# TensorE column tiles of 64 in place of 32 for the work between recurrence steps

**Trace summary.** The page is one execution under the profiler, slowest core; times in us unless marked ns, Lnnn a source line. Parts: engine busy times, 40 slices in busy tenths (PEclk is TensorE's granted clock), DMA queues, the critical chain, the costliest instruction groups (busy, mean ns, idle before and its releaser), DMA issues.

```text
span 222.2 us, 25339 instructions
## 1 busy us (share of the span) xinstructions
PE 205.9 (93%) x11616; PEld 176.4 (79%) x11616; DVE 163.8 (74%) x477; ACT 131.7 (59%) x684; POOL 35.5 (16%) x93
## 2 busy tenths in 40 slices
PE   6988574699999999999999999999999999999993
PEld 6756455579797979898888888888989797979793
DVE  2874962489999898989898998989999899242100
ACT  3351431375858585767676666767675757585441
POOL 2000010012121212121211121111111211111111
PEclk9999978899999999999999999999999999999999
DMA  6999051119272836265535644483626111000000
GB/s 201 380 404 351 18 207 59 50 38 330 85 260 72 288 137 248 84 231 196 203 119 178 235 155 177 121 304 91 240 74 226 56 30 66 24 24 25 24 24 24
DMA packets 14197, 33.64 MB, mean 151 GB/s; under 512 B 1376, under 2 KB 9824, under 8 KB 12512
## 3 DMA queue, kind: packets, MB, share of 16 engines
q1 hardware_dynamic: 13440, 31.99, 41.5%
q10 hardware_dynamic: 736, 1.42, 1.7%
HBM read 29.20 MB, written 4.19 MB: 150 GB/s over the span
## 4 chain that ended last, share of the span: by engine, by line
PE 86%; DMA 6%; issue 4%; SPq 1%; POOL 0%; POOLq 0%; ACT 0%
PE psum L437 39%; PE psum L428 15%; PE psum L387 7%; PE psum L377 7%; PE psum L417 7%; PE psum L397 7%; DMA third<-in_x 6%; PE psum L407 4%; SPq L153 1%; SPq L168 0%; SPq L157 0%; POOL out_sb L231 0%; POOLq L52 0%; ACT h L328 0%; POOLq L230 0%
## 5 line engine op out<-in xcount | busy, mean ns | idle before, releaser
L437 PEld LDWEIGHTS psum<-h,Wxh_sb 128*32 128x32 f32 x8192 | 116.0, 111 | 27.0 <-ACT h L328 22.3
L328 ACT ACTIVATE h<-psum 128x16 f32<-128x16 f32 x512 | 87.8, 183 | 72.7 <-PE psum L437 62.3
L437 PE MATMUL psum<-h,Wxh_sb 128*32 128x16 f32 x8192 | 126.4, 186 | 2.9 <-issue 2.1
L686 DVE SCALAR_TENSOR_TENSOR conv_acc<-x_sb,params,conv_acc 128x256 f32<-128x256 f32 x168 | 76.3, 508 | 0.0
L428 PE MATMUL psum<-x,Wxh_sb 128*32 128x128 f32 x1056 | 49.4, 277 | 0.4 <-issue 0.2
L231 POOL TENSOR_TENSOR out_sb<-x,h 128x128 f32<-128x128 f32 x64 | 31.0, 506 | 99.7 <-ACT h L328 99.7
L654 DVE SCALAR_TENSOR_TENSOR x<-psum,params,x_sb 128x128 f32<-128x128 f32 x64 | 19.4, 345 | 18.2 <-PE psum L417 14.2
L428 PEld LDWEIGHTS psum<-x,Wxh_sb 128*32 128x32 f32 x1056 | 25.0, 110 | 1.3 <-issue 1.3
L387 PE MATMUL psum<-slots,diag 128*32 128x128 f32 x512 | 23.9, 276 | 2.2 <-issue 2.2
L417 PE MATMUL psum<-y,Wo_sb 128*32 128x128 f32 x544 | 21.8, 274 | 3.7 <-issue 3.7
L280 ACT ACTIVATE z_sq<-z_exp,shifts 128x128 f32<-128x128 f32 x64 | 24.8, 393 | 0.1
(11 more groups left out here) (54 smaller groups left out, 112.3 us busy)
## 6 DMA issues: line engine op xcount, KB each, us to landing
slots<-in_x SPq DMA_DIRECT2D x13, 1280.0 KB, 5.7
x_sb<-in_xp SPq DMA_DIRECT2D x8, 512.0 KB, 7.0
out_dram<-out_sb SPq DMA_DIRECT2D x32, 128.0 KB, 1.7
x_now<-in_xb SPq DMA_DIRECT2D x14, 256.0 KB, 2.6
early<-in_x_first SPq DMA_DIRECT2D x3, 512.0 KB, 8.6
third<-in_x SPq DMA_DIRECT2D x2, 640.0 KB, 12.1
early<-in_x_first ACTq DMA_DIRECT2D x1, 512.0 KB, 5.3
Wxh_sb<-in_Wxh ACTq DMA_DIRECT2D x1, 512.0 KB, 8.4
```

The costliest lines, as they stand in the source:

```text
L328: nc.scalar.activation(h[:, m, s, :].rearrange("p (j b) -> p j b", j=2), src, ACT.Tanh).then_inc(h_ready[m], 1)
L437: last = nc.tensor.matmul(to[q * Q:(q + 1) * Q], Wh_sb[:, k, at:at + Q], before, start=False, stop=k == 1, skip_group_check=True)
L686: ins = nc.vector.scalar_tensor_tensor(out=(conv if last else conv_acc)[:, k, :, :], in0=x_sb[:, k, :, first:first + JCOLS], scalar=params ...
```

**Starting point.**

| | before |
|---|---|
| time, median of 3 (us) | 224.01 |
| the profiled execution's own time (us) | 223.95 |
| its span (us) | 222.2 |
| PE busy | 205.9 us, 93% |
| PEld (weight loads) busy | 176.4 us, 79% |
| DVE busy | 163.8 us, 74% |
| ACT busy | 131.7 us, 59% |
| chain that ended last | PE 86%, DMA 6%, issue 4% |

**Task.**

```python
# L0: gated scan
conv = conv_b + sum(x_pad[:, k:k + L, :] * conv_w[k, 0] for k in range(K))
proj = conv @ Wp + bp                       # (.., 128)
B_t, C_t = softplus(proj[..., :N]), tanh(proj[..., N:])      # N = 64
u = x @ Ws + bs                             # (.., 64)
state = decay * state + dt * b_t * u_t      # for each t
y = c_t * state
x = x + y @ Wo + bo                         # Wo: 64 x 256
# L1: recurrence, H = 256
xW = x @ Wx + b                             # "drive"
h = tanh(h @ Wh + xW[t])                    # for each t
x = x + hs
```

**Change tried.** The drive, the outputs, u and the projections take a tile width `w`. It is 64 by default, so inside the loop these four use two column tiles of 64 where they used four of 32. The outputs and the drive ahead of the loop are called with a width of 128 (one tile). The small matmul on the convolution's bias ahead of the loop also goes from 32 to 64. The convolution, whose weights are diagonal blocks of 32, and the recurrence step stay at four tiles of 32. All sums and data are the same.

```diff
+W = 2 * Q
...
-            def project(f, k):
-
-                for c in range(TILES):
-                    at = f * N + c % 2 * Q
-                    last = nc.tensor.matmul(z_ps[c * Q:(c + 1) * Q, f * P:(f + 1) * P].rearrange("p (b t) -> p t b", b=BH),
-                                            Wps_sb[:, k, at:at + Q], conv[:, k, c // 2, :].rearrange("p (t b) -> p t b", b=BH),
+            def project(f, k, w=W):
+
+                for c in range(P // w):
+                    at = f * N + c * w % N
+                    last = nc.tensor.matmul(z_ps[c * w:(c + 1) * w, f * P:(f + 1) * P].rearrange("p (b t) -> p t b", b=BH),
+                                            Wps_sb[:, k, at:at + w],
+                                            conv[:, k, c * w // N, :].rearrange("p (t b) -> p t b", b=BH),
                                             start=k == 0, stop=k == 1, skip_group_check=True)
...
-            def inputs(src, k):
+            def inputs(src, k, w=W):
...
-            def outputs(m):
+            def outputs(m, w=W):
 
                 to = x1_ps.rearrange("p (m j n) -> p m j n", m=2, j=2)
                 for j in range(2):
-                    for c in range(TILES):
-                        at = m * P + c * Q
-                        last = nc.tensor.matmul(to[c * Q:(c + 1) * Q, m, j, :], Wo_sb[:, j, at:at + Q],
+                    for c in range(P // w):
+                        at = m * P + c * w
+                        last = nc.tensor.matmul(to[c * w:(c + 1) * w, m, j, :], Wo_sb[:, j, at:at + w],
                                                 y[:, :, :].rearrange("p t b -> p (t b)"),
                                                 start=True, stop=True, skip_group_check=True)
...
-            def drive(part, i):
+            def drive(part, i, w=W):
 
                 m, k = i // 2, i % 2
-                for q in range(TILES):
-                    at = m * P + q * Q
-                    nc.tensor.matmul(rec_ps[part][m][q * Q:(q + 1) * Q, 0:HCOLS], Wx_sb[:, k, at:at + Q],
+                for q in range(P // w):
+                    at = m * P + q * w
+                    nc.tensor.matmul(rec_ps[part][m][q * w:(q + 1) * w, 0:HCOLS], Wx_sb[:, k, at:at + w],
                                      x1[:, part, k, :], start=False, stop=False, skip_group_check=True)
...
-            outputs(0)
-            outputs(1)
+            outputs(0, P)
+            outputs(1, P)
...
             for i in range(4):
-                drive(0, i)
+                drive(0, i, P)
```

More of the change, by code:

```diff
@@ L401, in project @@
                     last.then_inc(z_ready, 1)
-            def inputs(src, k):
-                for c in range(TILES):
-                    at = 2 * N + c % 2 * Q
-                    last = nc.tensor.matmul(z_ps[c * Q:(c + 1) * Q, 2 * P:3 * P].rearrange("p (b t) -> p t b", b=BH),
-                                            Wps_sb[:, k, at:at + Q], src[:, k, c // 2, :].rearrange("p (t b) -> p t b", b=BH),
+            def inputs(src, k, w=W):
+                for c in range(P // w):
+                    at = 2 * N + c * w % N
+                    last = nc.tensor.matmul(z_ps[c * w:(c + 1) * w, 2 * P:3 * P].rearrange("p (b t) -> p t b", b=BH),
+                                            Wps_sb[:, k, at:at + w],
+                                            src[:, k, c * w // N, :].rearrange("p (t b) -> p t b", b=BH),
                                             start=k == 0, stop=k == 1, skip_group_check=True)
-            def outputs(m):
+            def outputs(m, w=W):
                 to = x1_ps.rearrange("p (m j n) -> p m j n", m=2, j=2)
                 for j in range(2):
-                    for c in range(TILES):
-                        at = m * P + c * Q
-                        last = nc.tensor.matmul(to[c * Q:(c + 1) * Q, m, j, :], Wo_sb[:, j, at:at + Q],
+                    for c in range(P // w):
+                        at = m * P + c * w
+                        last = nc.tensor.matmul(to[c * w:(c + 1) * w, m, j, :], Wo_sb[:, j, at:at + w],
                                                 y[:, :, :].rearrange("p t b -> p (t b)"),
@@ L452, in _ @@
                 for k in range(2):
-                    for c in range(TILES):
-                        w = f * N + c % 2 * Q
-                        last = nc.tensor.matmul(x1_ps[c * Q:(c + 1) * Q, f:f + 1], Wps_sb[:, k, w:w + Q],
+                    for c in range(2):
+                        last = nc.tensor.matmul(x1_ps[c * W:(c + 1) * W, f:f + 1], Wps_sb[:, k, f * N:(f + 1) * N],
                                                 params[:, V_CONVB + k:V_CONVB + k + 1], start=k == 0, stop=k == 1,
```

**Forecast.** TensorE's own order was taken to bound the loop; width switches cost 1.46 us a block, 23 us over 16 blocks, less a little for fewer waits on h: 224 + 20 = 244 us, range 221 to 266.

**After the run.** The kernel now needs 10.1% more time.

The kernel takes 246.43 us (median of 4 runs, 245.89 to 247.37) against 223.99 us before (median of 4): a ratio of 1.1006, 95% interval 1.0932 to 1.1081. It is slower by 22.4 us. An execution can fall into a slower state, as one of the kernel with 128-wide tiles in the loop did (255.52 us), and the medians leave it out. The profiled execution has a span of 245.0 us against 222.2.

What follows compares the result with a forecast made beforehand.

Steps and rivals of the forecast that it cites:

- Halving the instructions gains nothing in a piece: Loop, 11 of 16 pieces a block: two tiles of twice the width need about the same 0.45 us; no gain.
- Each change of width makes the next matmul wait for the array: At 22 width switches a block, a matmul of another width waits until the array is empty, up to a short matmul's latency.
- The rival: Follow-up runs' theory: a 64-wide matmul itself costs more; 28 us between gathered kernels, about 233 us with half taken back.
- The size of it: Each width switch in the loop: about half of the possible wait, 0.09 us, an estimate; a full wait is 0.17 us.
- the seven pieces of 16: Pieces of 16 instructions in a block: both switches lie on the path, 7 x 0.18 = 1.26 us.
- The four pieces of 8: Pieces of 8 instructions in a block: most cost hides in the wait for h, 0.05 us each, 0.2 us.
- fewer waits for h: Over the loop: a little taken off the 23 us of switch cost, leaving 20 us added to 224.
- The forecast of the other side: Loop: widths mix freely, fewer loads and issues start each step sooner; 3.5 us gained, 220 us; chance of faster 0.14.

**Why the prediction was right.**

The main cause: TensorE pays for each change of column tile width in its order of instructions, 0.10 us behind the 16-column matmuls of a step and 0.14 us behind the 128-column matmuls of a piece of other work. The change put 22 of them into every block of 16 steps, on a chain that TensorE itself bounds, and a block went from 11.58 to 13.32 us. The kernel went from 224.0 to 246.4 us; 244 had been forecast, in a range of 221 to 266.

- **Halving the instructions gains nothing in a piece.** Held. Four 32-wide tiles already ran at once, so that two of 64 stream for as long. Ahead of the loop, where 64-wide work follows 64-wide work, 8 instructions for u run 0.47 us until the projection starts, against 0.46 us for the 16 of before. With both outputs gathered in one piece, that piece took 1.02 us at 64 and 0.89 at 32; the 0.13 us between them are no more than the 0.14 that a piece half as long paid for its one change of width.
- **Each change of width makes the next matmul wait for the array.** Held. With the same 64-wide matmuls gathered in four places instead of eleven, the widths cost 0.89 us a block in place of 1.74 (256.8 us with all tiles at 32, 269.2 us with 64, in the same order). With half of the 64-wide matmuls of the large pieces taken back to 32 and as many changes of width, the time did not fall but rose to 252.6 us. The rival, that a 64-wide matmul itself costs more, had asked for 28 us between the two gathered kernels, which lie 12.4 us apart, and for 233 us with the half taken back. The Trainium skill says so too, in "TensorEngine Tiling (Array Packing)", Key Properties: changing the tiling mode drains TensorE, while going from one tile to another of the same mode does not. This case agrees as far as its traces go: there is a wait, of 0.10 to 0.14 us, at each change between tiles of 128x32 and of 128x64, and no such wait between tiles of one width. That the array runs wholly empty is not shown: by the modelled ends the next matmul still starts 0.07 us before the last one is through, where it had been 0.20. Nor is it shown how the 0.10 to 0.14 us divide between that wait and a first load that is no longer hidden.
- **The size of it.** It was put at 0.09 us a change, half of a matmul's latency; it measures 0.12 on average (0.96 us from step to step against 0.725, for two changes). In the seven pieces of 16 part of it was hidden after all: where the step ahead of it had waited for h (0.81 us from step to step by the timeline before, in three of the seven pieces), the extra is 0.15 us, in the other four 0.22 to 0.25. Together they make 1.41 us a block against a forecast of 1.26.
- **The four pieces of 8.** Their cost was put at 0.05 us each, as the wait for h would hide most of it; it is 0.08 on average, 0.33 us a block. In three of them it took 0.63 to 0.65 us from step to step and now takes 0.74 to 0.77, so that the slack in the wait for h was smaller than two changes of width. In the fourth, at the turn of a block, it took 0.75 to 0.77 us before and takes 0.75 now: there all of it was hidden.
- **Why the total still fits.** The loop cost 28 us and not 23, and about 5 us came back in its first iterations, where 3 had been taken off, and for another reason: not fewer waits for h, but idle stretches of TensorE between 22 and 50 us that summed to 8.3 us before and 3.9 after. So the hit at 244 rests in part on luck: two sizes were too low and offset each other. That TensorE's instructions are fewer (10,352 against 11,616 in the whole kernel) fits, and other traces go the same way: of idle time put down to issue between 22 and 50 us the gathered kernel has 6.6 us with tiles of 32 (11,616 instructions) and 3.3 with 64 (10,352), the one with 128-wide tiles 2.6 (9,968). But no run varied the instructions alone, so that this cause is not shown. The granted clock in the same stretch was 0.88 before and 0.94 after, so a part of the 5 us is the clock's: before, it fell to 1.2 GHz twice, behind the idle times of 2.25 and 3.72 us, for some 6.7 us in all, and after the change once, behind the one of 2.13 us, for some 3.4. How the 5 us split between the two stays open.
- **The forecast of the other side,** 220 us from free mixing of widths, needed steps to start sooner. They start later: a step's loads, which before the change ran some 0.1 us ahead of its matmuls, under the work before them (loads from 121.71 us, matmuls from 121.81), now begin only 0.17 us after the last load of the piece has ended, together with their first matmul.

**What to carry to other kernels.**

On a chain of short matmuls keep one tile shape throughout, even where a wider tile would save half the instructions: in the profile the price shows as idle time ahead of weight loads that is put down to issue and to no semaphore, here 0.17 us behind each piece of 16. Behind the smaller pieces the profile put the same 0.17 us down to the wait for h, though the part of h that was needed had been ready for 0.18 us; so look at when the named releaser was done. Where two widths are needed, count the changes and not the matmuls, and gather work of one width, unless that leaves gaps in which the chain waits for something else: gathering alone took this kernel from 224 to 257 us. To price a piece, compare the same step beside a piece of its own width and beside one of the other; both stand in one trace.

**What the runs showed that I had not expected.**

- The price of a change depends on what stands before it: behind 128-column matmuls 0.14 us, behind 16-column ones 0.10. Moving it from the beginning of a piece to its middle made a piece 0.04 us longer and the kernel 6 us slower (some 5 of them from the longer pieces), though there was less 64-wide work.
- The width of the first load behind a change is paid: with tiles of 128 in place of 64 for the outputs and the drive inside the loop, a piece took 0.05 us more, at 4 instructions as at 2, and the kernel took 251.9 us. In the changed kernel's own trace the loads of the two widths last 191 and 137 ns. The Trainium skill, "TensorE: Matmul & The Clock Gate", section LDWEIGHTS, has a load take its columns divided by 1.2 in ns; by that the 64 columns more are an estimated 53 ns, and the trace agrees on that difference, with 54. The loads themselves last longer than by that rule: 191 ns where 128 columns would take an estimated 107, and the trace decides.
